# A two-layer transformer: the windowed attention of layer 1 with scores on row and column groups of TensorE and values produced transposed

### What is the reference?

```python
def _block_local_attn(q, k, v, window):       # B=8, H=16, T=256, D=8, window 64
    qb = q.reshape(B, H, nb, W, D)
    ...
    k2 = jnp.concatenate([kp, kb], axis=3)    # previous and own window
    v2 = jnp.concatenate([vp, vb], axis=3)
    base = (j > i) & (j <= i + W)
    scores = jnp.einsum('bhnqd,bhnkd->bhnqk', qb, k2) * scale
    scores = jnp.where(mask[None, None], scores, jnp.asarray(-1e+30, scores.dtype))
    p = jax.nn.softmax(scores, axis=-1)
    out = jnp.einsum('bhnqk,bhnkd->bhnqd', p, v2)
...
h = _layernorm(x, axis=-1) * (1 + ca) + sa
x = x + ga * _L1_attn_ref(h, L1_attn_Wq, L1_attn_Wk, L1_attn_Wv, L1_attn_Wo)
```

### What was edited?

Layer 1 gets an attention of its own, `attention1`. K and Q come from one job and are copied out plainly; GpSimd spreads the keys (`Kz`, four masked copies with the scale folded in), and the queries are not spread. The scores of four units of a tile are made in one burst: four masks into four banks, then eight matmuls of 32 rows, each on its own row group (heads) and column group (window). The values take V as the weights (128x32, column group c) and the transposed probabilities as the moving side, 32 matmuls of 64 columns for a tile, so their result is transposed (`OL`); a job LT turns it back before the division by the sum, and CT turns it again for the output projection. There are four banks for scores and one each for transposes and outputs. GpSimd normalises instead of ScalarE.

```diff
@@ -31,7 +31,8 @@
 K_LOC1 = K_LOC0 + 2 * 64
 K_Q0 = K_LOC1 + 2 * 128
 K_Q1 = K_Q0 + 128
-K_S = K_Q1 + 256
+K_S1 = K_Q1
+K_S = K_S1 + 4
 K_GK = K_S + 4
 K_H = K_GK + 8
 K_TRI = K_H + 16
@@ -691,9 +692,7 @@
                 if L0 and isinstance(b, int) and b == -1 and k == 4:
...
                     dve.wait_ge(s_turned, 1)
-                    for j in range(2):
-                        nc.vector.tensor_copy(m["WqD1"][:, :, j, :], bankT[0][:, 0:128].rearrange("p (g f) -> p g f", g=2))
-                    nc.vector.tensor_copy(m["w1T"][:], bankT[0][:, 128:512].rearrange("p (w f) -> p w f", w=3))
+                    nc.vector.tensor_copy(m["w1T"][:], bankT[0][:].rearrange("p (w f) -> p w f", w=4))
...
+def attention1(nc, m):
+
+    W, KW, NU = 64, 128, 8
+    VB = 32
+    JOBS = [(1, "T", 1), (2, "KQ", 1), (3, "LT", -1), (4, "V", 1), (5, "CT", -1), (6, "Y", -1)]
+    NAMES = [name for _, name, _ in JOBS]
...
+        KQ = [sb(f"KQ{k}", [P, 2, T * P]) for k in range(2)]
+        Kz = [sb(f"Kz{k}", [P, 4, PAD + T * P]) for k in range(2)]
+        V_sb = [sb(f"V{k}", [P, 16 + 4 * H * VB]) for k in range(2)]
+        V = [v[:, 16:16 + 4 * H * VB].rearrange("p (g e) -> p g e", e=VB) for v in V_sb]
+        prob = sb("prob", [P, 4, 512])
+        nmax = sb("nmax", [P, 2, 4])
+        pT = sb("pT", [P, NU, 512])
+        OL = sb("OL", [P, 512])
+        rec = sb("rec", [P, T * H])
+        comb = sb("comb", [P, T * H, HD])
+        combT = sb("combT", [P, T, P])
+        yg = sb("yg", [P, T, C])
...
+        bankS = [pb(f"S{p}") for p in range(4)]
+        bankT, bankO = pb("T"), pb("O")
+        bankJ = [pb("J0"), pb("J1")]
+        bank_of = {name: bankJ[i % 2] for i, name in enumerate(NAMES)}
...
+            def normalise(b):
+                pool.wait_ge(s_mv, b)
+                wait(pool, filled["T"], b)
+                settle(pool)
+                nc.gpsimd.tensor_scalar_mul(negmean[:], mv[:, :, 0], -1.0)
+                link(nc.gpsimd.tensor_scalar_add(veps[:], mv[:, :, 1], 1e-5))
+                link(nc.gpsimd.tensor_tensor(rstd[:], veps[:], m["mhalf"][:, 0:T], ALU.pow))
+                link(nc.gpsimd.tensor_tensor(shift[:], rstd[:], negmean[:], ALU.mult))
+                link(nc.gpsimd.tensor_tensor(xn[:], x[:, bass.ds(T * b, T), :], rstd[:].unsqueeze(2).to_broadcast([P, T, C]), ALU.mult))
+                nc.gpsimd.tensor_tensor(xn[:], xn[:], shift[:].unsqueeze(2).to_broadcast([P, T, C]), ALU.add).then_inc(s_xn, 1)
+
+            def spread_keys(b, par):
+                pool.wait_ge(read["KQ"], b + 1)
+                settle(pool)
+                for s in range(4):
+                    last = nc.gpsimd.tensor_scalar(Kz[par][:, s, PAD:], KQ[par][:, 0, :], con[:, K_S1 + s:K_S1 + s + 1], 1.0,
+                                                   ALU.mult, ALU.mult)
+                last.then_inc(s_Kz, 1)
+
+            def slot(b, k, par):
+                if k == 3 and has(b + 1, 0, B):
+                    spread_keys(b + 1, 1 - par)
+                if k == 4 and has(b, 2, B + 1):
+                    ff_rstd(nc, pool, m, b - 2)
+                if k == 7 and has(b, 0, B - 2):
+                    normalise(b + 2)
+                if k == 7 and has(b - 1, 0, B):
+                    pool.wait_ge(read["Y"], b)
+                    xt = x[:, bass.ds(T * (b - 1), T), :]
+                    nc.gpsimd.tensor_tensor(xt, xt, yg[:], ALU.add).then_inc(s_x, 1)
+
...
+            def softmax_shift(n, b, k):
+                p = k % 4
+                dve.wait_ge(s_scores, 2 * b + k // 4 + 1)
+                s3 = bankS[p][:].rearrange("p (h k) -> p h k", h=4)
+                mx = nmax[:, p % 2, :]
+                link(nc.vector.tensor_reduce(mx, s3, AX, ALU.max))
+                wait(dve, s_tr, n - 3)
+                nc.vector.tensor_tensor(prob[:, p, :].rearrange("p (h k) -> p h k", h=4), s3,
+                                        mx.unsqueeze(2).to_broadcast([P, 4, KW]), ALU.subtract).then_inc(s_shift, 1)
+
+            def combine(b):
+                dve.wait_ge(filled["LT"], b + 1)
+                o = bank_of["LT"][:].rearrange("p (g e) -> p g e", e=16)
+                link(nc.vector.reciprocal(rec[:], o[:, :, 8]))
+                wait(dve, filled["CT"], b)
+                nc.vector.tensor_tensor(comb[:], o[:, :, 0:8], rec[:].unsqueeze(2).to_broadcast([P, T * H, HD]), ALU.mult)\
+                    .then_inc(read["LT"], 1)
+
...
+            def slot(b, k, par):
+                if has(b, 0, B):
+                    softmax_shift(NU * b + k, b, k)
+                if k == 3 and has(b, 2, B + 1):
+                    dve.wait_ge(s_x, b)
+                    ff_stats(nc, dve, m, b - 2)
+                if k == 4 and has(b - 1, 0, B):
+                    combine(b - 1)
+                if k == 7 and has(b, 0, B - 2):
+                    stats_of(b + 2)
+                if k == 7 and has(b - 1, 0, B):
+                    gate_y(b - 1)
...
+                elif name == "KQ":
+                    last = nc.scalar.copy(KQ[par][:].rearrange("p a k -> p (a k)"), bank[:])
...
+            def store_probs(n, half, u):
+                act.wait_ge(s_tr, n + 1)
+                wait(act, s_pv, half - 1)
+                nc.scalar.copy(pT[:, u, :], bankT[:]).then_inc(s_pT, 1)
+
+            def slot(b, k, par):
+                if isinstance(b, int) and b == B and k == 4:
+                    act.wait_ge(m["s_ff_rstd"], 1)
+                    for t in range(T):
+                        nc.scalar.activation(m["first_xn"][:, t, :], x[:, t, :], ACT.Identity, bias=m["ff_shift"][:, t:t + 1],
+                                             scale=m["ff_rstd"][:, t:t + 1])
+                if k == 0 and has(b - 1, 0, B):
+                    store_probs(NU * b - 1, 2 * b - 1, NU - 1)
+                if k > 0 and has(b, 0, B):
+                    store_probs(NU * b + k - 1, 2 * b + (k - 1) // 4, k - 1)
+                if has(b, 0, B):
+                    act.wait_ge(s_shift, NU * b + k + 1)
+                    nc.scalar.activation(prob[:, k % 4, :], prob[:, k % 4, :], ACT.Exp).then_inc(s_prob, 1)
+                if k == 2 and has(b - 1, 0, B):
+                    act.wait_ge(s_pv, 2 * b)
+                    wait(act, filled["LT"], b - 1)
+                    nc.scalar.copy(OL[:], bankO[:]).then_inc(s_OL, 1)
+                for at, name, db in JOBS:
+                    if at == k and has(b + db, 0, B) and name not in ("LT", "Y"):
+                        evacuate(b + db, (par + db) % 2, name)
+
...
+                elif name == "KQ":
+                    pe.wait_ge(read["T"], b + 1)
+                    for i, w in enumerate((wk, wq)):
+                        last = nc.tensor.matmul(bank[:, 256 * i:256 * i + 256], w, hT[:, PAD:PAD + T * P], start=True, stop=True)
+                elif name == "V":
+                    for w in range(4):
+                        at = PAD + W * (w - 1)
+                        last = nc.tensor.matmul(bank[:, C * w:C * w + C], hT[:, at:at + P], wv, start=True, stop=True)
+                elif name == "LT":
+                    pe.wait_ge(s_OL, b + 1)
+                    for t in range(T):
+                        for half in range(2):
+                            last = nc.tensor.transpose(bank[:, 256 * t + P * half:256 * t + P * half + P],
+                                                       OL[:, 256 * half + P * t:256 * half + P * t + P], ident)
+                elif name == "CT":
+                    pe.wait_ge(read["LT"], b + 1)
+                    for t in range(T):
+                        last = nc.tensor.transpose(bank[:, P * t:P * t + P],
+                                                   comb[:, H * t:H * t + H, :].rearrange("p h d -> p (h d)"), ident)
+                else:
+                    pe.wait_ge(read["CT"], b + 1)
+                    for t in range(T):
+                        last = nc.tensor.matmul(bank[:, C * t:C * t + C], combT[:, t, :], wo, start=True, stop=True)
+                last.then_inc(filled[name], 1)
+
+            def scores(b, t, par):
+
+                if t == 0:
+                    pe.wait_ge(s_Kz, b + 1)
+                mask = m["maskb"][:, 128 + 128 * t:256 + 128 * t].unsqueeze(1).to_broadcast([P, 4, KW])
+                for p in range(4):
+                    wait(pe, s_shift, NU * b + 4 * t - 4 + p + 1)
+                    nc.tensor.matmul(bankS[p][:], identb[:], mask, start=True, stop=False)
+                for j in range(2):
+                    at = P * t + W * j
+                    for p in range(4):
+                        last = nc.tensor.matmul(bankS[p][W * j:W * j + W, :], KQ[par][32 * p:32 * p + 32, 1, at:at + W],
+                                                Kz[par][32 * p:32 * p + 32, :, at:at + KW], start=False, stop=True,
+                                                tile_position=(32 * p, W * j))
+                last.then_inc(s_scores, 1)
+
+            def turn(n, r):
+                pe.wait_ge(s_prob, n + 1)
```

(187 more changed lines are left out.)

### What did one profiled run look like?

The page is one execution under the profiler, slowest core; times in us unless marked ns, Lnnn a source line. Parts: engine busy times, 40 slices in busy tenths (PEclk is TensorE's granted clock), DMA queues, the critical chain, the costliest instruction groups (busy, mean ns, idle before and its releaser), DMA issues. The chain is left out here.

```text
span 728.9 us, 14021 instructions
## 1 busy us (share of the span) xinstructions
PE 650.4 (89%) x4679; PEld 547.4 (75%) x4679; DVE 434.9 (60%) x1186; ACT 367.7 (50%) x763; POOL 166.0 (23%) x389
## 2 busy tenths in 40 slices
PE   4599999999969999999999996999999999756764
PEld 1367777778859999999999993777777777634443
DVE  4367778777855343343244623667767676478984
ACT  1255564555438566566566544656655564332320
POOL 1533444333320101101101102010111101235532
PEclk9699999999979999999999997999999999767996
DMA  8900000000010000000000000000000000000000
GB/s 295 272 16 2 1 1 2 0 0 1 1 31 1 1 2 1 1 2 0 0 0 1 2 1 1 1 1 2 1 0 0 0 1 1 1 0 8 14 15 22
DMA packets 11651, 12.83 MB, mean 18 GB/s; under 512 B 1552, under 2 KB 7624, under 8 KB 11600
## 3 DMA queue, kind: packets, MB, share of 16 engines
q1 hardware_dynamic: 8128, 7.71, 3.3%
q10 hardware_dynamic: 3472, 4.47, 2.0%
HBM read 11.08 MB, written 1.10 MB: 17 GB/s over the span
## 5 line engine op out<-in xcount | busy, mean ns | idle before, releaser
L1299 PE MATMUL e_Y<-w,e_hid 128*128 128x128 f32 x1024 | 124.6, 275 | 0.0
L1213 ACT ACTIVATE e_hid<-e_H,b1T 128x256 f32<-128x256 f32 x256 | 100.4, 476 | 47.8 <-PE e_H L1290 47.5
L1299 PEld LDWEIGHTS e_Y<-w,e_hid 128*128 128x128 f32 x1024 | 119.9, 192 | 0.0
L771 ACT COPY a_pT<-a_T 128x512 f32<-128x512 f32 x112 | 65.8, 587 | 93.0 <-PE a_T L898 92.9
L920 PEld LDWEIGHTS a_O<-a_V,a_pT 128*128 128x128 f32 x768 | 97.5, 194 | 14.6 <-issue 13.8
L605 DVE TENSOR_REDUCE a_nmax<-a_S 128x4 f32<-128x512 f32 (+1 forms) x112 | 77.3, 690 | 51.6 <-PE a_S L890 48.9
L920 PE MATMUL a_O<-a_V,a_pT 128*128 128x18 f32 (+1 forms) x768 | 96.9, 263 | 0.1
L1145 DVE SCALAR_TENSOR_TENSOR e_acc<-e_Y,e_sel,e_acc 128x128 f32<-128x128 f32 x112 | 34.2, 347 | 104.4 <-PE e_Y L1299 104.4
L776 ACT ACTIVATE a_prob<-a_prob 128x512 f32<-128x512 f32 x112 | 71.1, 635 | 37.3 <-DVE a_prob L607 37.2
L607 DVE TENSOR_TENSOR a_prob<-a_S,a_nmax 128x512 f32<-128x512 f32 x112 | 77.5, 692 | 5.3
L898 PE MATMUL a_T<-con,a_prob 128*128 128x128 f32 x448 | 71.1, 281 | 5.4 <-ACT a_prob L776 5.4
(11 more groups left out here) (256 smaller groups left out, 1151.1 us busy)
## 6 DMA issues: line engine op xcount, KB each, us to landing
w<-in_L_ffn_W ACTq DMA_DIRECT2D x1, 2048.0 KB
rows<-modulation SPq DMA_DIRECT2D x1, 2048.0 KB, 12.9
gates<-modulation SPq DMA_DIRECT2D x2, 512.0 KB, 7.0
out<-x SPq DMA_DIRECT2D x8, 128.0 KB, 1.8
wmod<-in_L_wmod SPq DMA_DIRECT2D x2, 384.0 KB, 6.3
con<-constants SPq DMA_DIRECT2D x1, 654.0 KB, 4.2
wraw<-in_L_ffn_w_down SPq DMA_DIRECT2D x1, 176.0 KB, 2.5
wraw<-in_L_ffn_w_gate SPq DMA_DIRECT2D x1, 128.0 KB, 2.0
```

The lines of the kernel that those rows point to most:

```text
L771: nc.scalar.copy(pT[:, u1 % 2, :], bankT[u1 % 2][:]).then_inc(s_pT, 1)
L1213: nc.scalar.activation(hid[e % 2][:, c, :], bankH[c][:, 0:T * P], ACT.Gelu_apprx_tanh, bias=m["b1T"][:, HC * e + c:HC * e + c + 1]).then_i ...
L1299: last = nc.tensor.matmul(bankY[e % 2][:, C * t:C * t + C], hid[e % 2][:, c, P * t:P * t + P], m["w2"][:, HC * e + c, :], start=c == 0, st ...
```

### How fast was the old version?

| | |
|---|---|
| median of 3 runs | 729.5 us (728.4 to 731.43) |
| profiled execution, span | 728.9 us |
| PE, PEld busy | 650.4 us (89%), 547.4 us (75%) |
| DVE, ACT, POOL busy | 434.9 us (60%), 367.7 us (50%), 166.0 us (23%) |
| 520 to 540 us: PE, DVE, ACT busy | 20.00, 14.07, 11.63 of 20 us, PEclk 1.00 |
| mean of one: maximum L605, subtract L607 (DVE) | 690 ns, 692 ns |
| mean of one: Exp L776, pT copy L771 (ACT) | 635 ns, 587 ns |

### Did it help?

Faster: a run takes 4.3% less time than it did.

The kernel after takes 698.88 us (697.93 to 700.24, 4 runs) against 730.44 us (4 runs of before, beside it): a ratio of 0.957, 95% interval 0.9545 to 0.9589. The profiled executions have spans of 697.6 and 728.9 us, so 31.3 us are to be explained. A batch is one batch entry, eight units; a step runs from the transposes of one unit to those of the next.

A forecast was written before the change was run, and what follows sets the result against it. TensorE bound layer 1's attention at 22.7 us a batch; afterwards score bursts and the transposes, pT copy and Exp loop give 21.1. Eight batches save 1.6 each, 12 us, fill and drain stay: 718 us, range 698 to 745.

The forecast's parts named there:

- Where TensorE stood: Layer 1's attention before: TensorE busy all the time at full clock, 22.7 us a batch; spreads on VectorE and ScalarE off this path.
- Score bursts: Layer 1's scores on TensorE: four row groups together, 1.7 us for four units besides masks, against 3.4; saves 3.4 a batch.
- Value bursts: Layer 1's values on TensorE: 64 small instructions in four column groups, about 2 us a burst, 4 a batch against 6.5.
- The loop: Layer 1's attention: transposes, pT copy and Exp through TensorE and ScalarE take 2.07 us a unit, with one bankT now.
- The sum, step by step: Layer 1's batch: 5.7 us for two slots, twice; two value slots 2.8 each, two others 2.07: 21.1 us.
- Fill and drain: Around the eight batches of layer 1's attention: claimed to stay as they were, while the batches save 12 us.
- The forecast's other side: Layer 1's score bursts: row groups run one after another, 6.8 us a burst, kernel about 800 us; slower given 0.26 overall.
- A clock that drops in the stage: Layer 1's attention: clock drops because TensorE idles a quarter of the stage; no size or chance of its own given.

### Why the direction was right and the size wrong

The change made the kernel 31 us faster, 698.9 us. The forecast was 718 us, 12 us faster, with a range of 698 to 745: the result lies at its very edge, and the gain is over two and a half times the one forecast.

**The main cause.** Before, layer 1's attention was bound by TensorE: busy 20.00 of 20 us at full clock, 22.1 us for eight units. The change cuts TensorE's time for scores and values, because multiplications on different row and column groups of the array run together. The scores of four units (a unit is four heads of one tile) went from 4 x 0.86 = 3.4 us to 1.04, the values from 4 x 0.81 = 3.2 us to 1.03. Two bursts of each stand in a batch, so this takes 9 us off TensorE's 22.1; 4.2 of them are gained, because other waits then set the pace. Eight units now take 17.9 us; the 63 steps from the first unit to the last take 140.9 us instead of 174.1, and that is the gain. Two runs bear this out at about the clock of after: with the same value multiplications ordered one column group after another the kernel took 734.1 us, 30 us of it in these steps, and with the scores on row groups only 712.0 us, 11 us of it in this attention.

**Where TensorE stood.** The forecast took the stage before as bound by TensorE and the spreads as off the path. Right: with three of four masked copies of keys and queries left out of the kernel before, from the third batch on, it took 730.7 us against 730.1, a ratio between 0.9991 and 1.002.

**Score bursts: mis-sized, 1.7 us forecast and 1.04 measured.** The forecast let four row groups run together but had the two windows, on two column groups, follow one another (4 x 0.43). They run together as well, eight tiles at once. With the column groups taken away the burst took 1.93 us and the kernel 712.0 us, 11 us of the difference inside this attention: that is what the column groups of the scores are worth, and most of what this term was short of. The Trainium skill, "TensorE: Matmul & The Clock Gate", Part 3 on row and column tiling, says that row and column tiles compose and gives a span of one multiplication plus about 4 ns for each further tile. The trace agrees in kind, with another figure: eight starts 6.7 ns apart.

**Value bursts: mis-sized, about 2 us forecast and 1.03 measured.** The forecast kept nearly the price that it read from layer 0's K projection, 0.034 us an instruction with 128 columns. Here an instruction with 64 columns costs 0.016 us: with the groups overlapping, the pace followed the columns. In a slot with a value burst and the layer-norm transposes TensorE needs 0.59 + 1.03 + 0.27 = 1.89 us, the time that such a slot took when the Exp was made shorter and just less than the 1.94 of the loop that the next point describes, so the two slots of a batch with values, forecast at 2.8 us, take 1.94 and 2.14.

**The loop: right in kind, slightly too long.** The forecast said that the loop of transposes, their copy out of PSUM (to pT) and Exp would now bind at 2.07 us a unit. Measured are 1.94, and 1.86 in one plain slot. Most of the difference is a reading: the 0.86 us from transposes to copy were counted from 563.07 us, where the weight load of the transposes starts; the transposes themselves start at 563.18, which gives 0.75, and after shows 0.77. With the Exp cut from 0.63 to 0.42 us the kernel took 688.9 us, 10 less, of which about 6 by estimate are the shorter Exp. But only three of eight slots followed it fully. The plain slot of 2.00 us did not: there TensorE waits 0.33 us for ScalarE's copy of the transposed layer-norm output and then makes K and Q. After a score burst 2.41 us pass to the transposes that need it (2.5 forecast). The Trainium skill, "TensorEngine Tiling (Array Packing)", under PSUM Bottleneck, says that after a tiling speed-up the copy out of PSUM may become the bottleneck; here the loop through the pT copy and the Exp did, in part of the slots.

**The sum, step by step.** Forecast 5.7 + 5.7 + 2 x 2.8 + 2 x 2.07 = 21.1 us a batch; measured from 522.81 to 540.54 it is 4.90 + 4.89 + 1.94 + 2.14 + 2.00 + 1.86 = 17.7. Score slots give 1.6 of the difference, value slots 1.5, the others 0.3. The batch before was taken from one pair of transposes, 22.7 us, where the mean is 22.1; that 0.6 us a batch made the forecast gain larger, and is luck. Over eight batches, at the mean of 17.9 us after, (21.1 - 17.9) x 8 = 26 us, less 5 for this luck and less 3 for the fill and drain of the next point, is 18 us; the forecast missed by 19.

**Fill and drain: forecast unchanged.** The stretches before the first unit and after the last take 2.0 and 0.8 us more. GpSimd spreads the first keys 2.9 us after they are there, behind memsets and a normalisation, and TensorE waits 2.73 us for them. Both fills start at half clock; full clock comes back at 450 to 451 us before and at 460 to 461 after.

**The forecast's other side, row groups one after another and 800 us,** did not come about: with row groups alone the score burst took 1.93 us, where one after another would be 6.8. Where the scores were put on a single row group, which removed much of the overlap (5.7 us a burst), the kernel took 810 us, but with the clock down to 0.67 to 0.91, so the figures agree partly by chance. A clock that drops in the stage, a weaker rival, came but small: 0.90 to 1.00 over stretches of 20 us between 460 and 580 us; what made it drop was not tried.

### What carries over to other kernels?

Small multiplications that stand on different row and column groups of the array multiply their overlap (here eight at once), if neighbours in TensorE's queue stand on different groups. Here eight instructions in a row on one tile let the groups meet for half of them, and sixteen in a row on one column group lost nearly the whole gain. Put the group in the innermost loop. Size the burst by the columns that one tile streams, then look for the loop through the other engines that binds next, since the gain stops there. Here taking work off two engines while TensorE was full gained nothing.

### What was not expected of the hardware?

The order of the same 64 value instructions is worth a factor of three: 1.03 us with the group innermost, 3.12 us with it outermost.

The granted clock fell while TensorE was busy without a gap. With all scores on one 32-row group it went from 1.00 to 0.50 (2.4 to 1.2 GHz) in the last microsecond of a 5.7 us burst, with TensorE busy 2.00 of 2 us in the windows up to there; with long bursts of 18-column value multiplications it went from 1.00 to 0.50 within a burst. The kernel before issues the same 18-column multiplications, 0.81 us at a time between scores and transposes, and kept 1.00 from 460 to 620 us. The 20 us windows of the kernel after between 460 and 580 us show 0.90 to 1.00, so a little of this is in it too: one of its value bursts took 1.87 us, at 546 us. The Trainium skill, "TensorE: Matmul & The Clock Gate", Part 1, ties the clock to how busy TensorE has been recently; in these rows it fell although TensorE showed no gap just before. What makes the difference was not tried.

Going from the 128-row masks to the 32x64 tiles cost little: from the first of four masks to the first score are 0.96 us (523.30 to 524.26), and one mask before took 0.21, so about 0.1 us is left for the change of form.
